# Adjacency product with a low-rank gate: the start-up of factors, stacks and first logits rearranged

**Profiler page.** How to read it: one execution, slowest core, us unless ns; L and a number is a source line. 1 busy time by engine, 2 the same in 40 slices (tenths; PEclk the granted TensorE clock), 3 DMA queues, 4 the chain that set the end, 5 groups by cost and what they waited for, 6 DMA issues and landing times.

```text
span 514.1 us, 11391 instructions
## 1 busy us (share of the span) xinstructions
PE 495.2 (96%) x3276; PEld 312.5 (61%) x3276; DVE 349.7 (68%) x921; ACT 272.8 (53%) x888; POOL 214.6 (42%) x189
## 2 busy tenths in 40 slices
PE   7898999999999999999999999999999999999991
PEld 6557555676657556675747566665747666675530
DVE  4667765677847776767847776677747777577416
ACT  4799444564627445564627555464526655365500
POOL 2132304275423934266331934257241845247200
PEclk9999999999999999999999999999999999999996
DMA  7699979999599988999699996999699996996111
GB/s 227 204 361 338 376 234 261 363 311 367 179 337 342 373 290 246 330 346 373 193 311 349 372 334 209 337 335 377 197 306 346 370 366 175 342 335 212 39 44 41
DMA packets 145088, 147.14 MB, mean 286 GB/s; under 512 B 54960, under 2 KB 104112, under 8 KB 145072
## 3 DMA queue, kind: packets, MB, share of 16 engines
q1 hardware_dynamic: 145072, 146.95, 88.4%
HBM read 142.74 MB, written 4.19 MB: 286 GB/s over the span
## 4 chain that ended last, share of the span: by engine, by line
PE 93%; ACT 3%; DVE 2%; issue 1%; POOL 0%; DVEq 0%; POOLq 0%
PE Y L736 44%; PE FB L689 24%; PE MB L713 20%; ACT A L410 1%; PE MB L723 1%; PE Y L658 1%; PE Y L634 1%; PE Y L660 1%; ACT K L423 1%; ACT K L415 0%; ACT HY L406 0%; DVE HY L509 0%; DVE HY L576 0%; DVE HY L584 0%; DVE HY L582 0%
## 5 line engine op out<-in xcount | busy, mean ns | idle before, releaser
L736 PE MATMUL Y<-K,Z 128*64 128x512 f32 x1024 | 231.9, 598 | 0.0
L423 ACT ACTIVATE K<-MB 128x512 f32<-128x512 f32 (+3 forms) x288 | 149.6, 525 | 93.1 <-PE MB L713 90.6
L335 POOL TENSOR_TENSOR K<-K,A 128x512 f32<-128x512 f32 x96 | 122.0, 1278 | 141.8 <-DVE K L522 141.2
L522 DVE TENSOR_TENSOR FB<-FB,K 128x512 f32<-128x512 f32 (+1 forms) x224 | 126.8, 579 | 62.1 <-PE FB L689 59.8
L736 PEld LDWEIGHTS Y<-K,Z 128*64 128x64 f32 x1024 | 68.5, 136 | 124.2 <-issue 124.2
L713 PE MATMUL MB<-ident,K 128*128 128x128 f32 x960 | 140.5, 273 | 1.0 <-ACT K L423 1.0
L529 DVE CUSTOM_DVE_ANT_0 K<-FB,A 128x512 f32<-128x512 f32 (+1 forms) x224 | 126.3, 574 | 7.7 <-DVE FB L522 0.2
L689 PE MATMUL FB<-ident,L 128*128 128x128 f32 x768 | 113.4, 275 | 0.3 <-DVE deg_parts L529 0.2
L713 PEld LDWEIGHTS MB<-ident,K 128*128 128x128 f32 x960 | 111.1, 140 | 3.0 <-issue 2.6
L689 PEld LDWEIGHTS FB<-ident,L 128*128 128x128 f32 x768 | 87.5, 140 | 27.2 <-issue 18.6
L522 DVE TENSOR_TENSOR K<-FB,K 128x512 f32<-128x512 f32 x96 | 66.0, 688 | 51.8 <-PE FB L689 51.5
(11 more groups left out here) (69 smaller groups left out, 209.5 us busy)
## 6 DMA issues: line engine op xcount, KB each, us to landing
K<-in_adj SPq DMA_DIRECT2D x80, 1024.0 KB, 9.2
L<-in_adj SPq DMA_DIRECT2D x96, 512.0 KB, 6.9
Z<-in_x SPq DMA_DIRECT2D x32, 128.0 KB, 7.0
HY<-in_x SPq DMA_DIRECT2D x8, 512.0 KB, 8.8
out<-HY SPq DMA_DIRECT2D x7, 512.0 KB, 4.8
out<-HY SPq DMA_DIRECT2D x2, 256.0 KB, 2.6
K<-in_L_gnn_U SPq DMA_DIRECT2D x1, 128.0 KB, 3.2
ws<-in_L_gnn_w_scale SPq DMA_DIRECT2D x1, 0.5 KB, 5.7
```

The costliest lines, as they stand in the source:

```text
L335: pool.tensor_tensor(K[:, I, S, t, :], K[:, I, S, t, :], A[:, a_at[n]:a_at[n + 1]], ALU.mult).then_inc(pool_joined, 1)
L423: act.activation(K[:, S, I, t, 0:P * w], MB[:, j % NMB, 0:P * w], ACT.Copy, accum_out=deg_parts[:, W * S + t, part:part + 1]).then_inc(mir ...
L522: dve.tensor_tensor(goal, bank, own, ALU.add).then_inc(add_done, 1)
L736: last = pe.matmul(Y[C * h:C * (h + 1), k, :], Z[:, W * R + t, :], K[:, R, 2 * k + h, t, :], start=(R == 0 and t == 0), stop=(R == NS - 1 ...
```

**Timings so far.**

| what | before |
|---|---|
| time, median of 3 | 516.19 us |
| profiled execution: its time, its span | 515.9 us, 514.1 us |
| TensorE (PE) busy | 495.2 us, 96% |
| VectorE (DVE) busy | 349.7 us, 68% |
| ScalarE (ACT) busy | 272.8 us, 53% |
| GpSimd (POOL) busy | 214.6 us, 42% |
| chain that ended last | PE 93%, ACT 3%, DVE 2%, issue 1% |
| DMA | 147.14 MB, 88.4% of 16 engines |

**Computes.**

```python
# x (8, 2048, 64), adj W (8, 2048, 2048), U (2048, 16), all float32
Ws = 0.5 * (W + swapaxes(W, -1, -2))
A = sigmoid(U @ U.T)
K = Ws * A[None, :, :]
deg = maximum(K.sum(axis=-1), 1e-12)
d = rsqrt(deg)
K = K * d[:, :, None] * d[:, None, :]
out = layernorm(x + w_scale * einsum('bnm,bmc->bnc', K, x), axis=-1)   # over c, eps 1e-5
```

**Modification.** The identity's memset and selection come first on GpSimd, with a semaphore of their own, and the warm-up has 26 transposes, not 28. The split drops the two copies back to float32: it subtracts the bfloat16 parts themselves. ScalarE fills `right` part by part as each is made; VectorE fills `left` in two pieces, the first block's four tiles first. TensorE turns the first left stack and the four right ones, computes the first two rows of logits, and turns the other three left stacks then. Each row of logits waits for the columns it reads; first uses of the PSUM banks that held stacks wait for their copies.

```diff
@@ -110,7 +110,7 @@
     POOL_SCALE, POOL_ADD, POOL_CENTRE = 15, 24, 28
     DVE_TOTALS, DVE_SQUARES, STD_AT = 26, 29, 34
     LOGITS_FIRST, LOGITS_RATE = 3, 2
-    WARM_UP = 28
+    WARM_UP = 26
 
     ctx = ExitStack()
     with ctx:
@@ -140,8 +140,9 @@
         TR = T * RANK
         u_in = scratch[:, 0:TR].rearrange("p (t r) -> p t r", r=RANK)
         rest = scratch[:, TR:2 * TR].rearrange("p (t r) -> p t r", r=RANK)
-        parts_of_u = scratch[:, 2 * TR:5 * TR].rearrange("p (t s r) -> p t s r", s=3, r=RANK)
-        rounded = scratch[:, 5 * TR:5 * TR + TR // 2].bitcast(bf16).rearrange("p (t r) -> p t r", r=RANK)
+        high, middle = (scratch[:, 2 * TR + i * TR // 2:2 * TR + (i + 1) * TR // 2].bitcast(bf16)
+                        .rearrange("p (t r) -> p t r", r=RANK) for i in range(2))
+        lowest = scratch[:, 3 * TR:4 * TR].rearrange("p (t r) -> p t r", r=RANK)
 
         ident = sb("ident", [P, P])
         deg_parts = sb("deg_parts", [P, T, NS + 1])
@@ -193,6 +194,7 @@
         h_loaded = sem("h_loaded")
         u_loaded = sem("u_loaded")
         ws_loaded = sem("ws_loaded")
+        ident_made = sem("ident_made")
         const_made = sem("const_made")
         split_step = sem("split_step")
         left_made = sem("left_made")
@@ -228,7 +230,7 @@
         last_step = sem("last_step")
         last_std = sem("last_std")
         out_stored = sem("out_stored")
-        H_STEPS, HP_STEPS, CONSTS, LAST_STEPS, HT = 3, 6, 6, 9, T // 2
+        H_STEPS, HP_STEPS, CONSTS, LAST_STEPS, HT = 3, 6, 4, 9, T // 2
 
         adj_v = adj.rearrange("b (s t p) m -> b s p t m", t=W, p=P)
         x_v = x.rearrange("b (t p) c -> b p t c", p=P)
@@ -317,15 +319,15 @@
 
         @block.gpsimd
         def _(pool):
-            pool.memset(ident[:, :], 0.0).then_inc(const_made, 1)
+            pool.memset(ident[:, :], 0.0).then_inc(ident_made, 1)
+            pool.wait_ge(ident_made, 1)
+            pool.affine_select(out=ident[:, :], in_=ident[:, :], compare_op=ALU.not_equal, fill=1.0, base=0,
+                               pattern=[[-1, P]], channel_multiplier=1).then_inc(ident_made, 1)
             pool.memset(deg_parts[:, :, :], 0.0).then_inc(const_made, 1)
             pool.memset(eps_ln[:, :], EPS_LN).then_inc(const_made, 1)
             pool.memset(deg[:, :, 1], 2.0 * EPS_DEG).then_inc(const_made, 1)
             pool.memset(per_channel[:, :], 1.0 / C).then_inc(const_made, 1)
             pool.memset(UL, 0.0).then_inc(low_zeroed, 1)
-            pool.wait_ge(const_made, CONSTS - 1)
-            pool.affine_select(out=ident[:, :], in_=ident[:, :], compare_op=ALU.not_equal, fill=1.0, base=0,
-                               pattern=[[-1, P]], channel_multiplier=1).then_inc(const_made, 1)
 
             def join(b, n, first):
                 _, I, S, t, w, at = ROWS[n]
@@ -396,11 +398,10 @@
 
             act.wait_ge(const_made, CONSTS)
             act.activation(std[:, 0:1], eps_ln[:, 0:1], ACT.Sigmoid).then_inc(table_loaded, 1)
-            act.wait_ge(split_step, 6)
-            act.activation(right[:, :, 0:6, :].rearrange("p t (k s) r -> p t k (s r)", k=2),
-                           parts_of_u.rearrange("p t s r -> p t (s r)").unsqueeze(2).broadcast_to([P, T, 2, 3 * RANK]),
-                           ACT.Copy).then_inc(right_made, 1)
-            act.activation(right[:, :, 6:8, :], parts_of_u[:, :, 0:2, :], ACT.Copy).then_inc(right_made, 1)
+            for part, step, source, n in ((0, 1, high, 3), (1, 3, middle, 3), (2, 4, lowest, 2)):
+                act.wait_ge(split_step, step)
+                act.activation(right[:, :, part::3, :], source.unsqueeze(2).broadcast_to([P, T, n, RANK]),
+                               ACT.Copy).then_inc(right_made, 1)
             for c in range(NS):
                 act.wait_ge(ut_turned, upto_stack(1, c))
                 act.activation(UT[:, 1, columns_of(c)], stack_bank(STACKS.index((1, c))), ACT.Copy).then_inc(right_copied, 1)
@@ -486,30 +487,25 @@
         @block.vector
         def _(dve):
             dve.wait_ge(u_loaded, 16)
-            dve.tensor_copy(rounded, u_in).then_inc(split_step, 1)
+            dve.tensor_copy(high, u_in).then_inc(split_step, 1)
             dve.wait_ge(split_step, 1)
-            dve.tensor_copy(parts_of_u[:, :, 0, :], rounded).then_inc(split_step, 1)
+            dve.tensor_tensor(rest, u_in, high, ALU.subtract).then_inc(split_step, 1)
             dve.wait_ge(split_step, 2)
-            dve.tensor_tensor(rest, u_in, parts_of_u[:, :, 0, :], ALU.subtract).then_inc(split_step, 1)
+            dve.tensor_copy(middle, rest).then_inc(split_step, 1)
             dve.wait_ge(split_step, 3)
-            dve.tensor_copy(rounded, rest).then_inc(split_step, 1)
+            dve.tensor_tensor(lowest, rest, middle, ALU.subtract).then_inc(split_step, 1)
             dve.wait_ge(split_step, 4)
-            dve.tensor_copy(parts_of_u[:, :, 1, :], rounded).then_inc(split_step, 1)
-            dve.wait_ge(split_step, 5)
-            dve.tensor_tensor(parts_of_u[:, :, 2, :], rest, parts_of_u[:, :, 1, :], ALU.subtract).then_inc(split_step, 1)
-            dve.wait_ge(split_step, 6)
-            for part, k0, k1 in ((0, 0, 3), (1, 3, 6), (2, 6, 8)):
-                dve.tensor_copy(left[:, :, k0:k1, :],
-                                parts_of_u[:, :, part, :].unsqueeze(2).broadcast_to([P, T, k1 - k0, RANK])).then_inc(left_made, 1)
+            for t0, t1 in ((0, W), (W, T)):
+                for source, k0, k1 in ((high, 0, 3), (middle, 3, 6), (lowest, 6, 8)):
+                    dve.tensor_copy(left[:, t0:t1, k0:k1, :],
+                                    source[:, t0:t1, :].unsqueeze(2).broadcast_to([P, t1 - t0, k1 - k0, RANK])).then_inc(left_made, 1)
             dve.wait_ge(const_made, CONSTS)
             dve.wait_ge(low_zeroed, 1)
-            for side, c in STACKS:
-                if side == 0:
-                    dve.wait_ge(ut_turned, upto_stack(side, c))
-                    dve.tensor_copy(UT[:, 0, columns_of(c)], stack_bank(STACKS.index((side, c)))).then_inc(left_copied, 1)
-                else:
-                    dve.wait_ge(right_copied, c + 1)
-                    dve.tensor_copy(UL[LOW, columns_of(c)], UT[LOW, 1, columns_of(c)]).then_inc(low_copied, 1)
+            for c in range(NS):
+                dve.wait_ge(ut_turned, upto_stack(0, c))
+                dve.tensor_copy(UT[:, 0, columns_of(c)], stack_bank(STACKS.index((0, c)))).then_inc(left_copied, 1)
+                dve.wait_ge(right_copied, c + 1)
+                dve.tensor_copy(UL[LOW, columns_of(c)], UT[LOW, 1, columns_of(c)]).then_inc(low_copied, 1)
 
             def add(b, n):
                 f, I, S, t, w, at = ROWS[n]
@@ -628,30 +624,30 @@
 
         @block.tensor
         def _(pe):
-            pe.wait_ge(const_made, CONSTS)
+            pe.wait_ge(ident_made, 2)
 
             for i in range(WARM_UP):
                 pe.transpose(block_of(Y[:, 0, :], i % W), ident[:, :], ident[:, :])
-            pe.wait_ge(left_made, 3)
-            for i, (side, c) in enumerate(STACKS):
-                if i == 1:
-                    pe.wait_ge(right_made, 2)
+
+            def turn_stack(i):
+                side, c = STACKS[i]
+                if side == 0:
+                    pe.wait_ge(left_made, 3 if c == 0 else 6)
+                else:
+                    pe.wait_ge(right_made, 3)
                 stack = (left, right)[side].rearrange("p t k r -> p t (k r)")
                 for t in range(W):
                     last = pe.transpose(block_of(stack_bank(i), t), stack[:, W * c + t, :], ident[:, :])
                 last.then_inc(ut_turned, 1)
 
+            for i in range(1 + NS):
+                turn_stack(i)
+
             def logits(n):
                 _, I, S, t, w, _ = ROWS[n]
-                if n == 0:
-
-                    pe.wait_ge(right_copied, 1)
-                    pe.wait_ge(left_copied, 1)
-                    pe.wait_ge(low_copied, 1)
-                elif n == 2:
-                    pe.wait_ge(right_copied, NS)
-                    pe.wait_ge(left_copied, NS)
-                    pe.wait_ge(low_copied, NS)
+                pe.wait_ge(left_copied, I + 1)
+                pe.wait_ge(low_copied, I + 1)
+                pe.wait_ge(right_copied, S + 1)
                 if n >= 2:
                     pe.wait_ge(a_made, n - 1)
                 columns = slice(CH * (S + 1) - P * w, CH * (S + 1))
@@ -659,10 +655,14 @@
                           start=True, stop=False)
                 pe.matmul(Y[:, n % 2, 0:P * w], block_of(UL[:, CH * I:CH * (I + 1)], t), UT[:, 1, columns],
                           start=False, stop=True).then_inc(logits_made, 1)
+                if n == 1:
+                    for i in range(1 + NS, 2 * NS):
+                        turn_stack(i)
 
             def bank_free(b, f):
                 if f < NFB:
                     if is_zero(b):
+                        pe.wait_ge(right_copied, f + 2)
                         return
```

(1 more changed line is left out.)

**Forecast.** The start-up's chain of waits was taken to bound the gain, with TensorE full from 50 us on; first sigmoid at 9.6 instead of 12.65 us gives 516.2 - 3.05, about 513.1 us, range 511.6 to 515.4.

**Outcome.** Change in run time: -0.53%.

The changed kernel takes 513.69 us (median of 6 runs, 513.01 to 514.33) against 516.38 us before (515.44 to 518.32, 6 runs): ratio 0.9947, 95% interval 0.9934 to 0.9959, faster by half a per cent. The profiled execution of the changed kernel was the longest of its six, 514.33 us with a span of 512.5 us; the one before had 515.9 and 514.1 us. So the two traces show 1.6 us of the 2.7 us, and the rest has to be looked for in what differs from one execution to the next.

The account below looks back on a forecast made before the run.

Parts of the forecast that it names:

- The identity made first: Start-up, GpSimd: selection no longer waits behind the other memsets; warm-up starts near 1.35 instead of 3.30 us, 1.95 us sooner.
- The stacks in time: Start-up, VectorE and ScalarE: right stack ready for 6.6, first left part for 6.1 us; warm-up still sets the pace.
- The warm-up's length: Start-up, TensorE: two transposes fewer save 0.2 us, so the warm-up ends near 6.45 us.
- a slower warm-up: Start-up, lesser risk: a slower warm-up would take back part of the gain, up to about 1 us.
- The added waits: Rows of logits, TensorE: the added waits of each row should hide behind matmuls, costing nothing.
- The left stacks behind row 1: After the first two rows, TensorE: the moved left stacks cost no more than the third row's earlier gap.
- The loads: Batch 0, strongest way to no gain: loads, not started earlier, become the pace and absorb the head start, leaving 516 us.

**Why the prediction was right, and which step of it failed.**

The kernel became faster by 2.7 us (516.38 to 513.69 us) for the reason forecast: the first logits can be computed earlier, and TensorE, busy for 10.00 of the 10.00 us from 50 us on, carries that to the end undiminished. From the first product of batch 0 to the last instruction it took 463.0 us before and after, and 462.9 to 463.2 us in every variant, so only the first 50 us count. Forecast were 513.1 us and 3.05 us of gain. Two terms of that were mis-sized: the length of the warm-up, which differs from one execution to the next and can raise or lower the gain, and the cost of the added waits, which was put at nothing and lowers it.

**The identity made first.** Forecast: the warm-up starts near 1.35 instead of 3.30 us. It started at 1.53. This is the main cause of the gain: with the selection alone put back behind the other memsets, the kernel took 515.85 us, 2.2 us more than the changed kernel and 0.999 of the time before. The order mattered because a memset of 1.8 us for another buffer stood between the identity's own memset and its selection.

**The stacks in time.** Forecast: ready at 6.6 (right) and 6.1 us (left), level with the warm-up's end at 6.45. Measured 6.20 and 5.86 us. With the split and the stacks put back alone, TensorE waited 0.65 us for the left one behind the warm-up and, with a second wait for the right one, lost 1.1 us in all, and the kernel took 514.77 us. The identity needs the faster stacks to give its full gain, as forecast; neither part can be priced without the other, and the losses of the single undoings (2.2 us for the identity, 1.1 for the stacks, and 0.5, not clear of the spread of the runs, for the order) add up to more than the whole.

**The warm-up's length.** Forecast: 5.1 us for 26 transposes, by the pace of the 28 before. In the changed kernel's profile they took 5.81 us, in three other kernels that start them at the same 1.54 us, 4.88, 4.96 and 5.08 us. The first sigmoid came at 10.33 us in the former, and at 9.25 us in a kernel that differs from it only in the waits of other rows: 2.3 or 3.4 us sooner than before, against 3.05 forecast. The kernel before too shows more than one length, 5.33 us and, with only waits of the rows added, 5.63 us for 28. The 5.81 us are 0.22 us for each transpose, twice the 0.11 us that one takes right behind a warm-up of 4.88 us (eight in 0.87 us): the pace doubles at some moment, and not at the same one in each execution. In the kernel with the 4.88 us it doubles 5.38 us into the trace, after 18 transposes; in the changed kernel only at 7.55 us, after 28, when the warm-up is already over. TensorE had run transposes without a gap since 1.54 us in both. The granted clock that the profile prints is 1.00 for the whole of the first 10 us, but the traces hold no record of it ahead of 5.31 and 7.53 us, where it begins at its full level, just before the pace doubles; so ahead of that the 1.00 says nothing, and that the clock stood at half of it is read from the pace. The Trainium skill, page "TensorE: Matmul & The Clock Gate", Part 1, says that the point of transition varies by 500 ns either way from run to run, and warns against fitting a count of cold matmuls. The 18 and 28 slow transposes bear out the warning; the two moments lie 2.2 us apart, more than the page's figure allows. The prediction had named a slower warm-up as a lesser risk, worth up to about 1 us, and the changed kernel's trace shows it: its warm-up ended 0.9 us later than forecast.

**The added waits: the step that failed.** The prediction said that the added waits of each row should hide behind matmuls. They do not. From the third row's sigmoid to the first product the kernel took 36.90 us before and 37.61 us after. With only these waits added to the kernel before, the stretch took 37.71 us and the kernel 516.75 us, a ratio of 1.0012 (1.0003 to 1.0021); with 108 of the 120 waits left out of the changed kernel it took 37.11 us. In this stretch TensorE is the pace: a pair of rows and a fill took 1.33 us, and with six waits more 1.37 us. What released a row's weight load turned from ScalarE's sigmoid to TensorE's own issue. So waits that are met at once still took TensorE's time. By what step of its issue is not shown; the profile of the kernel before counts 75 more instructions with the 114 waits than without (11391 and 11466), about two for each of the 38 rows.

**The left stacks behind row 1.** Forecast: no more than the gap that the third row had anyway. Right: ScalarE's gap there was 0.61 us before and is 0.55 us now. With the old order and the old waits put back the kernel took 514.22 us, and by the traces the order gained about 1.2 us at the third sigmoid and the waits that came with it cost 0.7.

**The loads.** The prediction named as the strongest way to no gain that the loads of batch 0, not started earlier, become the pace. They hold nothing back: with the 108 waits left out the first product came 3.22 us earlier than before, and the rest took as long as ever.

So the sum by the traces is 3.4 us of head start where the warm-up took 4.9 us, less 0.7 us of waits: 2.7 us, as much as the medians differ. The forecast had 3.05 less nothing. That the sum meets the medians so closely is partly luck, since each trace is one execution: the changed kernel's own, with 5.81 us of warm-up, has 2.3 less 0.7, or 1.6 us. How the warm-up's length is spread over many executions is not shown. It fits that the execution with 5.81 us was the longest of its six, and that the four traced with 4.87 to 5.08 us were each the shortest or the second shortest of their kernels.

**What to carry to other kernels.**

Where one engine is full from some point to the end, only what comes before that point can be gained, and a microsecond won there arrives at the end whole; measure to the first instruction of the full stretch, and compare the rest once. Ask of each wait that is added inside a stretch where its engine is the pace whether an earlier wait in program order already covers it: 114 that were always met cost 0.8 us here. When two preparations run side by side, shortening one shows little until the other is shortened as well, so price them together.

**What the runs showed of the hardware that was not expected.**

The same 26 transposes, started at 1.53 to 1.54 us, took 5.81, 5.08, 4.96 and 4.88 us in four executions, while the profile's granted clock read 1.00, for want of a record of it in the first microseconds; a difference of a microsecond between two traces can come from that alone. And waits on semaphores that had long reached their value were not free on TensorE: six more for each pair of rows lengthened it from 1.33 to 1.37 us.
